# The guard of two softmax denominators as one maximum, the factor one half moved to the context

**Trace summary.** How to read it: one execution, slowest core, us unless ns; L and a number is a source line. 1 busy time by engine, 2 the same in 40 slices (tenths; PEclk the granted TensorE clock), 3 DMA queues, 4 the chain that set the end, 5 groups by cost and what they waited for, 6 DMA issues and landing times.

```text
span 372.3 us, 8106 instructions; the slowest of 8 cores (368.6 to 372.3 us)
## 1 busy us (share of the span) xinstructions
PE 341.8 (92%) x2720; PEld 294.8 (79%) x2720; DVE 291.5 (78%) x936; ACT 262.2 (70%) x669; POOL 222.0 (60%) x258
## 2 busy tenths in 40 slices
PE   8579976898969699989999999999999999999995
PEld 8459654687858597868898989888988898999984
DVE  1886678999996969996858859898979998964343
ACT  1551546695968497788767678988887979856561
POOL 3375569596776779665663644766664767640061
PEclk9895789698989899999999999999999999999999
DMA  6950123310101000011001010101030000000001
GB/s 196 271 192 0 52 106 121 149 43 2 42 2 44 2 11 33 3 43 30 16 1 45 2 43 2 43 2 44 2 100 2 2 1 4 2 0 3 0 2 56
DMA packets 5736, 15.93 MB, mean 43 GB/s; under 512 B 544, under 2 KB 2720, under 8 KB 5184
## 3 DMA queue, kind: packets, MB, share of 16 engines
q1 hardware_dynamic: 5696, 15.42, 13.1%
HBM read 14.90 MB, written 0.52 MB: 41 GB/s over the span
## 4 chain that ended last, share of the span: by engine, by line
PE 58%; DVE 25%; ACT 9%; issue 5%; DMA 2%; DVEq 0%; ACTq 0%
PE proj L1052 16%; PE context L1129 11%; PE proj L1237 8%; DVE scratch L799 6%; PE score L1052 6%; PE turn L1114 5%; PE proj L1222 4%; DVE den L849 4%; DVE prob L843 3%; PE proj L1078 3%; DVE scratch L795 2%; PE proj L1085 2%; PE turn L1161 2%; DMA ctx_a<-x 2%; DVE nm L836 1%
## 5 line engine op out<-in xcount | busy, mean ns | idle before, releaser
L448 POOL TENSOR_SCALAR prob<-prob,rden 128x256 f32<-128x256 f32 x64 | 35.5, 555 | 75.9 <-DVE rden L853 75.9
L424 POOL TENSOR_TENSOR scratch<-scratch 64x320 f32<-64x320 f32 (+1 forms) x48 | 51.4, 1071 | 40.8 <-DVE scratch L799 39.6
L799 DVE SCALAR_TENSOR_TENSOR scratch<-proj,sml,tabs 32x320 f32<-32x320 f32 (+1 forms) x96 | 58.5, 609 | 1.4
L649 ACT ACTIVATE pt<-turn 128x512 f32<-128x512 f32 x64 | 38.0, 594 | 27.1 <-PE turn L1114 26.6
L843 DVE SCALAR_TENSOR_TENSOR prob<-marked,es 128x160 f32<-128x160 f32 (+1 forms) x64 | 44.7, 699 | 1.4 <-ACT prob L601 0.7
L795 DVE SCALAR_TENSOR_TENSOR scratch<-proj,sml,tabc 128x320 f32<-128x320 f32 (+1 forms) x48 | 29.3, 609 | 18.8 <-ACT scratch L562 18.8
L1129 PEld LDWEIGHTS context<-pt,cvf 128*128 128x128 f32 x256 | 36.9, 197 | 6.0 <-ACT pt L649 2.2
L1129 PE MATMUL context<-pt,cvf 128*128 128x128 f32 x256 | 40.8, 283 | 0.7 <-ACT pt L649 0.7
L1129 PE MATMUL context<-pt,vf 128*128 128x128 f32 x256 | 39.5, 277 | 0.0
L1114 PE MATMUL turn<-cs,prob 128*128 128x128 f32 x256 | 38.9, 275 | 0.0
L601 ACT ACTIVATE prob<-sloc,nm,rq 128x256 f32<-128x256 f32 x64 | 38.1, 596 | 0.0
(11 more groups left out here) (156 smaller groups left out, 1020.1 us busy)
## 6 DMA issues: line engine op xcount, KB each, us to landing
wst<-wqkv SPq DMA_DIRECT2D x16, 384.0 KB, 3.0
wof<-wo SPq DMA_DIRECT2D x1, 2048.0 KB, 9.4
stage<-w1t SPq DMA_DIRECT2D x1, 1024.0 KB, 13.1
stage<-w3t SPq DMA_DIRECT2D x1, 1024.0 KB, 15.4
stage<-w2t SPq DMA_DIRECT2D x1, 1024.0 KB, 4.9
sml<-small SPq DMA_DIRECT2D x1, 674.5 KB, 10.4
ctx_a<-x SPq DMA_DIRECT2D x1, 512.0 KB, 6.2
stage<-xown SPq DMA_DIRECT2D x1, 512.0 KB, 4.1
```

The source lines that it names most:

```text
L424: pool.tensor_tensor(rot[0:ROT, u % 2, AT[i]], rot[0:ROT, u % 2, AT[i]], rot2[:, AT[i]], ALU.add).then_inc(sum_done, 1)
L448: pool.tensor_scalar(prob[:, t, C:W], prob[:, t, C:W], rden[:, t, 1:2], 1.0, ALU.mult, ALU.mult).then_inc(p_ready, 1)
L649: act.activation(pt[:, i, :], T[i][:, :], ACT.Copy).then_inc(pt_ready, 1)
L799: ins = dve.scalar_tensor_tensor(rot2[to:to + HALF, AT[i]], bank_[of:of + HALF, 0:n], head_bias(u, 3 * isk, at), tabs[at, pos], ALU.add, A ...
```

**Timings so far.**

| what | value |
|---|---|
| time, median of 3 | 374.58 us (374.07 to 378.34) |
| profiled execution | 374.13 us, span of its slowest core 372.3 us |
| spans of the 8 cores | 368.6 to 372.3 us |
| busy: TensorE, VectorE, ScalarE, GpSimd | 341.8, 291.5, 262.2, 222.0 us |
| the guard (L849), all 64 | 30.8 us, mean 482 ns |
| the guard between 60 and 160 us | 16.6 us in 20 of 64 |
| the shift (L836), all 64 | 19.5 us, mean 305 ns, median 204 ns, longest 3142 ns |
| the reciprocal (L853), all 64 | 9.6 us, 146 to 166 ns each |

**Task.**

```python
m = jnp.max(tv, axis=-1, keepdims=True)
e = jnp.exp(tv - m) * sel
pw = e / jnp.maximum(e.sum(axis=-1, keepdims=True), 1e-09)
...
pl = jax.nn.softmax(sl, axis=-1)
ctx_local = jnp.einsum('bhcqk,bhckd->bhcqd', pl, vw).reshape(Bq, NH, Sq, D)
merged = (ctx_sparse + ctx_local) * 0.5
...
g = _silu(_L0_ffn_ref(xn, L0_ffn_W1, L0_ffn_W2, L0_ffn_W3))
x = x + s * g
```

**Modification.** The denominators' tile gets a last axis of two: the sum and a constant. The constant is filled in once at the start. The guard becomes a maximum over that pair, written to a new tile, and no longer doubles the sum; the halving is the scale of ScalarE's context eviction.

```diff
-        den, rden = sb("den", [P, 2, 2], F32), sb("rden", [P, 4, 2], F32)
+        den, sden, rden = sb("den", [P, 2, 2, 2], F32), sb("sden", [P, 2, 2], F32), sb("rden", [P, 4, 2], F32)
...
+            pool.memset(den[:, :, :, :], DEN_MIN)
             pool.memset(prob[:, :, :], 0.0).then_inc(set_done, 1)
...
-                               scale=rq[:, u % RB, t:t + 1], accum_out=den[:, i, 1:2]).then_inc(exp_done, 1)
+                               scale=rq[:, u % RB, t:t + 1], accum_out=den[:, i, 1, 0:1]).then_inc(exp_done, 1)
...
-                act.activation(ctx_of(u, cols), X[:, cols], ACT.Identity, bias=bvh[:, u:u + 1]).then_inc(ctx_done, 1)
+                act.activation(ctx_of(u, cols), X[:, cols], ACT.Identity, bias=bvh[:, u:u + 1],
+                               scale=0.5).then_inc(ctx_done, 1)
...
-                                         ALU.is_ge, ALU.mult, accum_out=den[:, i, 0:1]).then_inc(sum_sel, 1)
+                                         ALU.is_ge, ALU.mult, accum_out=den[:, i, 0, 0:1]).then_inc(sum_sel, 1)
...
-                dve.tensor_scalar(den[:, i, :], den[:, i, :], DEN_MIN, 2.0, ALU.max, ALU.mult).then_inc(den_done, 1)
+                dve.tensor_reduce(sden[:, i, :], den[:, i, :, :], AX.X, ALU.max).then_inc(den_done, 1)
...
-                dve.reciprocal(rden[:, m % QT, :], den[:, m % 2, :]).then_inc(sel_done, 1)
+                dve.reciprocal(rden[:, m % QT, :], sden[:, m % 2, :]).then_inc(sel_done, 1)
```

**Predicted.** No engine was taken as full between 80 and 160 us, TensorE's chain as nearly unbroken afterwards. Five to eight long waits sum to 0 to +5 us, half reaching the end: 375.5 us, range 369.5 to 380.

**After the run.** The kernel needs nearly the same time, 0.38% more.

The changed kernel took 375.96 us (median of 15 runs), the kernel before 374.23 us beside it. The ratio is 1.0038, 95% interval 1.0019 to 1.0056: nearly the same, slightly slower. The profiled execution took 375.96 us, with a span of 374.2 us on its slowest core, core 5. Disturbed runs, in which the cores of one die show a lower clock, are left out of all ratios, intervals and mean spans, but not of the medians.

What follows compares the result with a forecast made beforehand.

Steps and rivals of the forecast that it cites:

- the long guards: Guard on VectorE: median 180 ns, longest 3595 ns; long ones wait for GpSimd, a maximum would not, at some 0.16 us.
- the shift would inherit the wait: Shift behind the guard on VectorE: takes over its wait, less about 0.45 us for mark and reciprocal done meanwhile.
- the early reciprocal: GpSimd no longer idles for the reciprocal: it runs on into the scaling, 0.48 us, sometimes the next subtraction, 0.79 us.
- 0 to 0.8 us net: Shift, per long wait: -0.45 us plus 0.48 to 1.27 us of GpSimd running on, so 0 to +0.8 us.
- the forecast loss of 0 to 5 us: Before 160 us: five to eight long waits, each 0 to +0.8 us, together 0 to +5 us.
- half of the loss: Kernel's end: half of the 0 to +5 us from the waits before 160 us was allowed to reach it.
- the half factor: Halving moved into ScalarE's context eviction: claimed to cost ScalarE nothing.
- the fill: Constants filled in once at the start: claimed to cost below 0.2 us extra.
- the gains after 160 us: From 160 us on TensorE's chain is almost unbroken, so a change on VectorE buys little there.
- The rival, 368 us: Shift enters a gap before GpSimd's scaling; eight waits each return 0.5 to 1 us, TensorE's clock rises; over 2% faster: 0.12.

**Why the prediction was right in the time and half wrong in the reason.**

The prediction was 375.5 us, range 369.5 to 380, no change beyond 2% as the likeliest case. Measured were 375.96 us, a ratio of 1.0038 (1.0019 to 1.0056).

**The main cause.** The guard is the operation on the two denominators, which the change made a maximum over pairs; the shift, three instructions on in VectorE's queue, prepares the exponentials of the next tile; the selection masks the exponentials and sums them. The change removed a wait for GpSimd from the guard, and the shift took most of the same wait over. Between 60 and 160 us, the stretch in which VectorE counts, the guard's waits fell from 12.7 to 0.0 us per core, the shift's rose from 3.8 to 12.1 and the selection's from 7.1 to 10.6: 23.6 us in all before, 22.7 after. The proof is the kernel in which the shift too no longer waits (two instructions of one column): 366.33 us, ratio 0.9747, and 290.5 us in place of 298.5 for the pipelined loop over the 64 tiles (from the first search of the eight best keys to the last, mean of 8 cores). With the shift freed and the guard left waiting, the ratio was 1.0029 and the loop 298.0. Either alone buys next to nothing; both together buy 8 us, in which the granted clock has a part that was not told apart (0.93 to 0.98 between 60 and 160 us).

**That the long guards were waits for GpSimd, and that a maximum over pairs would not wait: right.** The guard's longest went from 3595 to 158 ns, its mean to 150 ns; 0.16 us was forecast. The Trainium skill, SBUF — State Buffer, section Who interferes with whom, says that a reduction on VectorE never contends with GpSimd on this chip, while an operation with scalars can, and one with two SBUF inputs does against GpSimd's reads. The three lines here agree: the reduction never above 158 ns, the shift up to 3558 ns, the selection (two SBUF inputs) up to 3.95 us.

**That the shift would inherit the wait, less about 0.45 us: right in the main.** At the five long waits of one core the guard had taken 1.74, 2.58, 2.86, 3.60 and 1.74 us, the shift in the same steps then took 1.23, 2.12, 2.32, 3.56 and 0.79: three times 0.46 to 0.54 us less, once 0.04 and once 0.95.

**That the early reciprocal lets GpSimd run on into its scaling of the probabilities: right; that the shift would pay 0.48 to 1.27 us for it at each long wait, 0 to 0.8 us net: wrong.** This is the step that failed. It happened at some waits and not at each. Of the 40 long waits on the 8 cores the shift sat through the scaling in 9, and in 14 of 40 in a second profile of the changed kernel; one of the five waits (3.56 us, for a guard of 3.60) did so on every core. At the others the shift got in ahead of the scaling, although that was ready. In all, the five waits of a core took 12.2 us in the guard before and 10.3 and 11.0 us in the shift after, 0.4 and 0.2 us less at each. With the reciprocal put behind the shift, so that GpSimd must pause, the shift sat through the scaling in none of the 40, and the five took 10.1 us: the early scaling cost it 0.2 and 0.9 us a core, not 2.4 or more. The forecast's sum was also short: eight waits of 0.8 us are over 6 us, not 5.

Who paid as well was the selection of one tile, shortly after. GpSimd, no longer pausing before its scaling, held it through five operations for 3.95 us, where it had taken 0.61. With the reciprocal behind the shift GpSimd paused for 0.30 us, that selection took 0.41 us, and the kernel 371.07 us, ratio 0.9884. So the forecast loss of 0 to 5 us in the first stage came as a gain of a few tenths at most waits, given back in one collision of 3.3 us.

**That half of the loss would reach the end, +0.9 us: not what happened.** The loop did not grow (298.9 before, 298.5 and 298.9 in two profiles after). Within it the first 20 tiles, to about 151 us, did take 0.3 and 0.8 us longer, but the rest took 0.7 and 0.8 us less. The measured rise, 0.26 to 0.38%, sits in the slowest core: the mean span over the 8 cores rose by 0.0 to 0.5 us, the slowest core's by 0.5 to 1.3 us. The first tile begins between 49.5 and 56.5 us depending on the core (50.1 to 54.7 before), and whether the change widens that, and how, was not found: with the constants filled in by VectorE in place of GpSimd the ratio was 0.9997, with them filled in by GpSimd but the old guard 1.0000, and these intervals overlap that of the change. The forecast's size was met partly by luck.

**That the half factor costs ScalarE nothing, that the fill is below 0.2 us, and that the gains after 160 us are worth little: right.** ScalarE's evictions of the context took 566 and 675 ns with the factor, 566 and 674 without, and the fill on GpSimd 109 ns. From 160 to 320 us guard, shift and selection together fell by 5.4 us on one core, and TensorE was busy 158 to 159 of 160 us there in both kernels.

**The rival, 368 us if the shift slipped in ahead of GpSimd's scaling:** it did slip in there at most waits, and gained a few tenths where 0.5 to 1 us was foreseen, but the granted clock between 60 and 160 us did not rise with it (mean of 8 cores 0.925 before, 0.932 and 0.923 in two profiles after), and the selection took the gain back.

**What to carry to other kernels.**

A wait for another engine belongs to the stretch of that engine's work, not to the instruction that shows it: before freeing one instruction, look for the next one in the queue that can wait for the same thing, and free them together or leave both. An ablation of two such waits needs all four corners of the square: here each alone measured next to nothing, both together 8 us. And a result that comes earlier starts its consumer earlier; if the consumer shares something with the producer, ask what the producer will meet next.

**What the runs showed of the hardware that was not expected.**

- VectorE did not always get in between GpSimd operations that followed each other without a pause: a selection of 0.4 us waited until the last of five had ended, 3.95 us in all on every core, and a shift of 0.2 us waited 3.56 us, through a subtraction and the scaling behind it. In the eight profiles that selection took 0.41 to 0.62 us wherever GpSimd had paused 0.30 or 0.60 us ahead of the first of the five, and 3.94 to 3.96 us wherever it had not. Other shifts did get in ahead of a scaling that followed at once (2.12 us, ending with the subtraction). What tells the two cases apart was not found.
- The same operation on the same data did not wait with one column (208 ns at most in 128) and waited up to 3558 ns with two. The Trainium skill, VectorE: DVE Perf Modes, section Mode 2×_2P — use both read ports for one tensor, tells of a mode in which the second port starts half-way through the outermost non-unit dimension; one column has none, which fits, but the page does not name that case.
